# Two seams of an attention and expert kernel: work of the next stage moved ahead of the last work of the one before

### What is the reference?

```python
def attention(x):                                   # x: (4, 512, 512), normalised rows
    x = lax.conv_general_dilated(x, conv_w, (1,), 'SAME', ...) + conv_b   # 3 taps, 512 -> 3*128
    q, k, v = jnp.split(x, 3, axis=-1)              # blocks of 128 tokens
    qh = jnp.einsum('btd,dhe->bthe', q, wq) + bq    # 16 heads of 64; kh, vh alike
    ...
    scores = jnp.einsum('bqhe,bkhe->bhqk', qh * scale, kh)
    p = softmax(where(causal, scores, -1e9))
    o = jnp.einsum('bhqk,bkhe->bqhe', p, vh)
    return (jnp.einsum('bqhe,hed->bqd', o, wo) + bo).reshape(N, L, 128) @ proj_w + proj_b

def experts(x):                                     # 8 experts, 2 of them for each token
    probs = softmax(xt @ gate_w.T)
    top_vals, top_idx = jax.lax.top_k(probs, 2)
    ...
    act = silu(h1) * h3                             # h1, h3: 512 -> 800
    y = weighted sum over the two experts of act @ w2

xn = layernorm(x)
out = x + attention(xn) + experts(xn)
```

### Which lines change?

The first token rows' transpose and split are done inside the front's last attention step, ahead of the eviction of the convolution's last part. The low parts of the fifth to seventh piece of the first expert's weights go from VectorE to GpSimd, and ScalarE's high part of the seventh comes behind its first expert tile. The down part of the last expert tile is emitted after the first eight of the sixteen query and key projections of the back's first batch; the wait for both parts of the last activations comes ahead of those eight. Of these, ScalarE evicts the first two key projections as well as the queries; then it copies the last activations' high part and issues the loads of the next batch's rows, whose transposes come after the 10th, 12th, 14th and 16th projection instead of the 4th, 8th, 12th and 16th. TensorE, ScalarE and VectorE run the back's three batches unrolled.

```diff
--- before.py
+++ after.py
@@ -47,6 +47,7 @@
 NPAD = NE + SPARE
 DUMP = SLOTS
 SBUF_END = 229344
+NEXT_X = ((3, 7, 11, 15), (9, 11, 13, 15))
 
 
 FA, FB = 3 * P, FF - 3 * P
@@ -64,6 +65,7 @@
 TAPS, PROJ = 3, 3
 NO = W * PROJ
 HP = H // 2
+EARLY = HP // 2
 GH = 8
 GP = GH // 2
 STEPS = TPB * H // GH
@@ -446,8 +448,10 @@
                                     self.qkvl[:, 2, blk * P:(blk + 1) * P],
                                     self.pwh[:, 2, half * 512:(half + 1) * 512], self.pwl[:, 2, half * 512:(half + 1) * 512])
             last.then_inc(self.proj_done, 1)
-            if between and not self.first and r < 2 * HP and r % 4 == 3:
-                between(r // 4)
+            if between and not self.first and r < 2 * HP and r in NEXT_X[b == 0]:
+                between(NEXT_X[b == 0].index(r))
+            if not self.first and b == 0 and r == 2 * EARLY - 1:
+                self.last_down()
             if self.first and r >= 2 * HP and r % 2:
                 between((r - 2 * HP) // 2)
 
@@ -470,8 +474,17 @@
                 act.wait_ge(self.proj_done, b * NP + (2 * c + 2))
                 self.nc.scalar.activation(self.qk[:, 1, c, :], self.banks[(2 * c + 1) % 4][:], ACT.Identity,
                                           bias=self.bks[:, c:c + 1]).then_inc(self.k_ready, 1)
-            elif between and c % 2 == 1:
-                between(c // 2)
+            else:
+                if b == 0 and c < EARLY // 2:
+                    act.wait_ge(self.proj_done, 2 * c + 2)
+                    self.nc.scalar.activation(self.qk[:, 1, c, :], self.banks[2 * c + 1][:], ACT.Identity,
+                                              bias=self.bks[:, c:c + 1]).then_inc(self.k_ready, 1)
+                if b == 0 and c == EARLY // 2 - 1:
+                    self.last_hi_aT()
+                if b == 0 and c == EARLY - 1:
+                    self.last_store()
+                if between and 2 * c + 1 in NEXT_X[b == 0]:
+                    between(NEXT_X[b == 0].index(2 * c + 1))
         if self.first:
             for n in range(TPB):
                 between(n)
@@ -480,12 +493,12 @@
 
     def dve_proj(self, dve, b, between):
         v = self.nc.vector
-        for c in () if self.first else range(HP):
+        for c in () if self.first else range(EARLY // 2 if isinstance(b, int) and b == 0 else 0, HP):
             dve.wait_ge(self.proj_done, b * NP + (2 * c + 2))
             v.tensor_scalar(self.qk[:, 1, c, :], self.banks[(2 * c + 1) % 4][:], self.bks[:, c:c + 1], None, ALU.add)\
                 .then_inc(self.k_ready, 1)
-            if between and c % 2 == 1:
-                between(c // 2)
+            if between and 2 * c + 1 in NEXT_X[b == 0]:
+                between(NEXT_X[b == 0].index(2 * c + 1))
         for r in range(2 * TPB):
             dve.wait_ge(self.proj_done, b * NP + (2 * HP + r + 1))
             half = slice((r % 2) * 512, (r % 2) * 512 + 512)
@@ -921,7 +934,7 @@
             if g >= STEPS - 2:
                 a.wait_ge(A.s_done, STEPS)
                 t["hi_first"](a, g - (STEPS - 2))
-            if g == STEPS - 1:
+            if g == STEPS - 2:
                 t["hi_xT"](a, 1)
 
         A.act_steps(a, 0, fill)
@@ -1068,15 +1081,20 @@
         A.dve_conv(d, 0, 2, (A.qkvh, A.qkvl), CONV_BANKS[2])
         d.wait_ge(A.mask_ready, 2)
         A.dve_proj(d, 0, lambda n: A.dve_lo_x(d, TPB + n, n, RING2))
-        A.dve_steps(d, 0, lambda g: A.dve_fill(d, 1, g, (t["qkvh"], t["qkvl"])))
+
+        def fill(g):
+            if g == STEPS - 1:
+                d.wait_ge(A.pT_ready, STEPS)
+                t["turn_x"](d, 1)
+                t["lo_xT"](d, 1)
+            A.dve_fill(d, 1, g, (t["qkvh"], t["qkvl"]))
+
+        A.dve_steps(d, 0, fill)
         d.wait_ge(A.pjb_loaded, 16)
-        t["turn_x"](d, 1)
-        t["lo_first"](d, 0)
+        t["lo_first"](v, 0)
         for n in range(TPB):
             if n == 2:
-                t["lo_first"](d, 1)
-            if n == 3:
-                t["lo_xT"](d, 1)
+                t["lo_first"](v, 1)
             d.wait_ge(A.out_done, n + 1)
             v.tensor_tensor(base[:, n, :], banks[OUT_BANKS[n]][:], A.pjb[:], ALU.add).then_inc(A.out_ready, 1)
 
@@ -1183,11 +1201,11 @@
             a.wait_ge(t["front_out"], TPB)
         hi_part(nc.scalar, i, None if i < FIRST else FIRST % 2, WCOLS).then_inc(hi_split, 1)
 
-    def lo_first(d, i):
-        d.wait_ge(hi_split, i + 1)
-        lo_part(nc.vector, i, None if i < FIRST else FIRST % 2, WCOLS).then_inc(lo_split, 1)
-
-    t.update(hB_done=hB_done, y_done=y_done, y_copied=y_copied, lo_split=lo_split)
+    def lo_first(eng, i):
+        eng.wait_ge(hi_split, i + 1)
+        lo_part(eng, i, None if i < FIRST else FIRST % 2, WCOLS).then_inc(lo_split, 1)
+
+    t.update(act_ready=(actA, actB), hB_done=hB_done, y_done=y_done, y_copied=y_copied, lo_split=lo_split)
     t.update(load_rows=load_rows, hi_xT=hi_xT, turn_x=turn_x, lo_xT=lo_xT, hi_first=hi_first, lo_first=lo_first)
 
     def sync(sp):
@@ -1239,6 +1257,9 @@
             lo_part(g, i, half, slot_at).then_inc(lo_split, 1)
 
 
+        for i in range(4, NPC):
+            pool.wait_ge(lo_split, i)
+            lo_first(g, i)
         pool.wait_ge(lo_split, NPC)
         for stored in t["base_stored"]:
             pool.wait_ge(stored, 16)
@@ -1317,7 +1338,7 @@
         tile(1)
         with pe.Fori(2, EXPERT_TILES) as n:
             tile(n)
-        down(EXPERT_TILES, *place(EXPERT_TILES - 1))
+        t["last_down"] = lambda: down(EXPERT_TILES, *place(EXPERT_TILES - 1))
 
     def scalar(a):
         s = nc.scalar
@@ -1356,16 +1377,16 @@
             if before:
                 store_y(n)
 
-        for i in range(2, NPC):
+        for i in range(2, FIRST):
             hi_first(a, i)
         tile(0, before=False)
+        hi_first(a, FIRST)
         tile(1)
         with a.Fori(2, EXPERT_TILES - 2) as n:
             tile(n)
         tile(EXPERT_TILES - 2, fetch=False)
         tile(EXPERT_TILES - 1, after=False)
-        hi_aT(EXPERT_TILES)
-        store_y(EXPERT_TILES)
+        t["last_hi_aT"], t["last_store"] = lambda: hi_aT(EXPERT_TILES), lambda: store_y(EXPERT_TILES)
 
     def vector(d):
         v = nc.vector
@@ -1412,8 +1433,8 @@
             up_part(n, 1)
             turn_act(n)
 
-        for i in range(2, NPC):
-            lo_first(d, i)
+        for i in range(2, 4):
+            lo_first(v, i)
         tile(0, before=False)
         with d.Fori(1, EXPERT_TILES - 1) as n:
             tile(n)
@@ -1454,6 +1475,10 @@
         with eng.Fori(0, NB - 1) as b:
             body(b, True)
         body(NB - 1, False)
+
+    def unrolled(body):
+        for b in range(NB):
+            body(b, b < NB - 1)
 
     def sync(sp):
         sp.wait_ge(t["y_done"], EXPERT_TILES)
@@ -1539,6 +1564,9 @@
 
         pe.wait_ge(A.zeroed, 4)
         pe.wait_ge(t["lo_split"], NE * NPC + WSPLITS)
+        for ready in t["act_ready"]:
+            pe.wait_ge(ready, EXPERT_TILES)
+        A.last_down = t["last_down"]
 
         def body(b, more):
             A.pe_proj(pe, b, (lambda n: transpose_x(b, n)) if more else None,
@@ -1553,13 +1581,20 @@
 
             pe.wait_ge(A.out_ready, b * TPB + (TPB - 1))
 
-        batches(pe, body)
+        unrolled(body)
 
     def scalar(a):
         def load_xs(b, n):
 
             rows = xn_d[bass.ds((b + 2) * LEN + n * P, P), :]
             a.dma_start(xs[:, n % 2, :], rows).then_inc(xs_loaded[n % 2], 16)
+
+        def last_hi_aT():
+            t["last_hi_aT"]()
+            for n in range(2):
+                load_xs(0, n)
+
+        A.last_hi_aT, A.last_store = last_hi_aT, t["last_store"]
 
         def body(b, more):
             def next_x(n):
@@ -1567,13 +1602,13 @@
                 if n + 2 < TPB:
                     load_xs(b, n + 2)
 
-            if more:
+            if more and b:
                 for n in range(2):
                     load_xs(b, n)
             A.act_proj(a, b, next_x if more else None)
             A.act_steps(a, b, (lambda g: A.act_fill(a, b, g, (A.qkvh, A.qkvl))) if more else None)
 
-        batches(a, body)
+        unrolled(body)
 
     def vector(d):
         v = nc.vector
@@ -1587,7 +1622,7 @@
                 d.wait_ge(res_ready, b * TPB + (n + 1))
                 v.tensor_tensor(res[:, n, :], banks[OUT_BANKS[n]][:], res[:, n, :], ALU.add).then_inc(A.out_ready, 1)
 
-        batches(d, body)
+        unrolled(body)
 
     return sync, gpsimd, tensor, scalar, vector
```

### Where does the old version spend its time?

How to read it: one execution, slowest core, us unless ns; L and a number is a source line. 1 busy time by engine, 2 the same in 40 slices (tenths; PEclk the granted TensorE clock), 3 DMA queues, 4 the chain that set the end, 5 groups by cost and what they waited for, 6 DMA issues and landing times. The chain is left out here.

```text
span 947.5 us, 18094 instructions
## 1 busy us (share of the span) xinstructions
PE 878.5 (93%) x5163; PEld 764.5 (81%) x5164; DVE 698.2 (74%) x1364; ACT 319.3 (34%) x866; POOL 486.7 (51%) x347
## 2 busy tenths in 40 slices
PE   4599899799999999999999999999869999999866
PEld 2378677799999999999999999999757787777655
DVE  6933984987788877888778887788828845983792
ACT  4325564422222222222222222222125634561492
POOL 2603771390932914929149291900017765776675
PEclk9899999999999999999999999999979999999999
DMA  9312546653451632636326363411041125104211
GB/s 340 105 45 90 217 189 256 178 159 96 144 147 44 191 99 71 171 94 191 100 71 169 95 191 100 136 42 44 22 151 39 45 79 189 43 24 140 82 46 67
DMA packets 118575, 111.34 MB, mean 118 GB/s; under 512 B 86608, under 2 KB 91728, under 8 KB 118544
## 3 DMA queue, kind: packets, MB, share of 16 engines
q1 hardware_dynamic: 26352, 65.05, 20.5%
q10 hardware_dynamic: 84912, 22.03, 10.4%
q0 software_dynamic: 7280, 23.86, 7.5%
HBM read 81.03 MB, written 29.88 MB: 117 GB/s over the span
## 5 line engine op out<-in xcount | busy, mean ns | idle before, releaser
L1393 DVE STREAM_TRANSPOSE banks<-act 32x224 f32<-32x224 f32 x624 | 263.9, 423 | 11.4
L87 PE MATMUL bank<-whi,xTh 128*128 x624 | 216.3, 347 | 4.5 <-DVE xTl L1173 4.5
L89 PE MATMUL bank<-whi,xTl 128*128 x624 | 216.1, 346 | 0.0
L88 PE MATMUL bank<-wlo,xTh 128*128 x624 | 215.4, 345 | 0.0
L1138 POOL CAST whi<-shared 128x1536 fp32r<-128x1536 f32 (+2 forms) x49 | 67.6, 1380 | 196.8 <-PE bank L1295 160.4
L1145 POOL TENSOR_TENSOR wlo<-shared,whi 128x1536 fp32r<-128x1536 f32 (+1 forms) x42 | 151.3, 3604 | 3.4
L87 PEld LDWEIGHTS bank<-whi,xTh 128*128 128x128 f32 x624 | 117.7, 189 | 7.7 <-issue 5.6
L88 PEld LDWEIGHTS bank<-wlo,xTh 128*128 128x128 f32 x624 | 117.9, 189 | 2.4
L89 PEld LDWEIGHTS bank<-whi,xTl 128*128 128x128 f32 x624 | 117.6, 188 | 0.7
L87 PE MATMUL bank<-whi,aTh 128*128 x234 | 92.1, 394 | 6.6 <-DVE aTh L1402 6.6
L1328 ACT ACTIVATE aTh<-banks 128x896 fp32r<-128x896 f32 x39 | 35.9, 921 | 177.8 <-DVE banks L1393 177.8
(11 more groups left out here) (277 smaller groups left out, 1615.9 us busy)
## 6 DMA issues: line engine op xcount, KB each, us to landing
shared<-in_experts SPq DMA_DIRECT2D x28, 768.0 KB, 4.5
shared<-in_experts SPq DMA_DIRECT2D x14, 832.0 KB, 4.4
expert_rows<-ysb ACTq DMA_DIRECT2D x39, 256.0 KB, 2.1
xrow<-dispatched_rows ACTq DMA_DIRECT2D x148, 64.0 KB, 2.8
xb<-in_x SPq DMA_DIRECT2D x4, 1024.0 KB, 8.2
first_raw<-in_experts SPq DMA_DIRECT2D x4, 768.0 KB, 8.6
res<-in_x SPq DMA_DIRECT2D x12, 256.0 KB, 4.7
out<-res SPq DMA_DIRECT2D x12, 256.0 KB, 2.2
```

Of the source, the lines that this page charges most:

```text
L87: nc.tensor.matmul(out, hi, rhi, start=first, stop=False)
L88: nc.tensor.matmul(out, hi, rlo, start=False, stop=False)
L89: return nc.tensor.matmul(out, lo, rhi, start=False, stop=last)
L1393: last = v.transpose(aT[32 * j:32 * (j + 1), :, 32 * i:32 * (i + 1)], act[32 * i:32 * (i + 1), :].rearrange("p (c f) -> p c f", c=AC) [:, ...
```

### How long did it take before?

| | before |
|---|---|
| median of 3 runs | 950.05 us (949.71 to 950.39) |
| profiled execution, its own time | 949.02 us |
| its span | 947.5 us |
| PE busy | 878.5 us (93%), 5163 instructions |
| DVE busy | 698.2 us (74%) |
| POOL busy | 486.7 us (51%) |
| ACT busy | 319.3 us (34%) |
| mean granted TensorE clock | 0.982 of full speed |

### What was predicted before the run?

TensorE was taken to bound both seams, so removed waits come off the end. The terms 5 + 3.5 + 2.3 + 2.4 + 0.7 sum to near 14 us, giving 936.0 us, range 932.0 to 942.0.

### Faster or slower?

New time over old: 0.9942, so faster.

The changed kernel took 945.41 us (median of 19 runs, 942.29 to 949.55) against 950.64 us for the kernel before beside it (947.02 to 956.52): a ratio of 0.9942, 95% interval 0.9925 to 0.9958. That is 5.2 us faster, where 14 us were forecast.

A forecast was written before the change was run, and what follows sets the result against it.

The forecast's parts named there:

- The seams: Two places, at the first expert and into the last three batches, where TensorE was taken to be the bound.
- the first one: Both seams: TensorE is busy nearly all the time, so a wait taken away comes off the end unless another engine is late.
- The wait for the last activations: Seam into the last three batches: TensorE's 6.6 us wait for the activations' low part falls to about 1.5, 5 us gained.
- The eight heads under the transposes: Same seam: eight projection heads, 24 matmuls at about 0.23 us, put 5.6 us of work in the activations wait.
- The slow matmuls: After the second seam's two waits: about 18 matmuls lasting 0.63 instead of 0.39 us give back 0.2 us each, 3.5 us.
- the second wait: Second seam: TensorE's 5.3 us wait for the next batch's rows, of which 3 us come back for the third load.
- The loads of the next batch's rows: Second seam: the first two loads, issued earlier, land under the down part; 2.3 of the 5.3 us wait gained.
- The first seam: At the first expert: the 2.4 us wait for the low part of the first rows goes.
- The 2.1 us wait ahead of the second expert tile: First seam: the second wait in that profile row, about 2.1 us, stays.
- The unrolled batches: Back's three batches: unrolling drops register arithmetic and a branch, 0.7 us gained.
- The fear on the other side: Third copy of a batch, new code on three engines, stalls TensorE by say 18 us: 954 us; slower given 0.03.

### Why was the prediction wrong?

The forecast was 936 us, 14 us faster, in a range of 932 to 942; the kernel came to 945.4 us, 5.2 us faster. The seams gave most of what was forecast; the step that failed was the first one, that a wait of TensorE taken away at a seam comes off the end unless another engine is late by then. Apart from the row loads nothing was late at the seams; the time was lost in the stages behind them, which the prediction took as unchanged.

**The main cause.** The change won about 11 us at the two seams by the traces, and about half of it was lost in the three batches of attention that follow, mostly because there VectorE's softmax scales (24 multiplications of probabilities by the reciprocals of their sums) met sums on GpSimd. Each scale reads two SBUF tensors and lasts 1.22 us alone; started while GpSimd adds two SBUF tensors, it waits for that sum and lasts up to 2.48 us. Attention came 10.3 us earlier and GpSimd's first tile only 3.8 us earlier (701.44 against 705.23 us), so the two ran at another offset, and the scales lost 7.3 us in all instead of 2.6 us. The last batch grew from 68.5 to 73.8 us: its scales lost 3.7 instead of 0.3 us, and TensorE's granted clock there fell from 0.98 to 0.91 of full speed. With GpSimd's elementwise work cut to one column in both kernels, the change was worth 12.7 us by the medians (948.31 to 935.62 us). With that work kept and only the scale's second operand moved to PSUM in the last batch, the changed kernel took 941.30 us instead of 945.41, and that batch 69.1 us.

**The wait for the last activations.** Forecast to fall from 6.6 to 1.5 us, it fell to 1.0 us. The eight heads under the transposes worked as argued.

**The slow matmuls.** Forecast: about 18 matmuls behind two waits get back to full speed, 3.5 us. Only the 12 behind the first wait did, about 2.4 us at 0.2 us each; behind the second wait, 4.0 us long, matmuls last 0.63 us again. The 0.63 and 0.39 us are the two levels of the clock, 1.2 and 2.4 GHz, and TensorE had sat idle before each fall. The forecast left 3 us of the second wait in place and still counted the slow stretch behind it as gain.

**The loads of the next batch's rows.** Forecast: 2.3 of 5.3 us gained. The first two loads were under the down part as argued, the third was issued amid the residual rows and waited for, 4.0 us. How much that gained is not clear of noise: in four executions of the kernel before, three of them with edits that leave these loads as they are, the wait was 3.9, 4.3, 5.2 and 5.3 us, and in four such executions of the changed kernel 3.9 to 4.1 us. So it is 0.7 us in the mean and at most 1.3 us, not 2.3. That the loads had been queued behind the residual rows was not so: these were issued from 699.12 us on, the row loads from 698.60.

**The first seam.** Forecast 2.4 us, measured 1.6 us (0.83 us by the trace, in an execution whose front ended 0.8 us later). Under the wait that went lay work of TensorE's own queue, which reads two numbers of the first expert tile into registers until 170.1 us, 0.3 us ahead of that tile's first matmul; the 0.8 us that stayed were taken for part of the wait. The 2.1 us wait ahead of the second expert tile stayed, as forecast.

**The unrolled batches.** Forecast 0.7 us, measured nothing: with the unrolling alone the kernel before took 950.90 against 950.36 us, a ratio of 0.9998 (0.9979 to 1.0016). The fear on the other side, that the third copy would stall TensorE, was empty too.

**What stays open.** Why this offset of attention to GpSimd has more meetings than the old one is only described; other offsets were not tried. How much the scales lose differs between executions: with its back unrolled the kernel before lost 3.4 us and took 70.8 us for the last batch. So the 5.3 us by which that batch grew hold for one pair of executions; with no scale lengthened it took 69.1 to 70.4 us, which leaves 3.4 to 4.7 us to the lengthened scales and the clock that fell with them. These two were not measured apart. For the first batch, which gave back 3.0 us (0.85 of them in slow matmuls at its start), the cause is shown only with GpSimd's work cut: then the change made it 0.3 us longer.

### What carries over to other kernels?

Work moved earlier on one engine changes what it runs beside for the rest of the kernel. Before a gain at a seam is carried to the end, look in the stages behind it for VectorE operations with two SBUF tensors beside GpSimd operations with two SBUF tensors, and price a meeting at the GpSimd operation's remaining time (here up to 1.3 us, 24 chances). Where such an operation lies on the chain that sets a stage's time, putting its smaller operand in PSUM takes it out of the conflict: here all eight multiplications of 128x1024 with one operand in SBUF and one in PSUM lasted 1.22 us, five of them beside GpSimd's sums.

### What was not expected of the hardware?

- GpSimd's add of a per-partition column took 1.57 us on 128x512, longer than its sum of two tensors (1.28 us), and lengthened a VectorE scale that met it by 0.5 us at most (1.70 us), where the sum of two tensors cost the sum's remaining time.
- The other way round such an operation lost as much as a sum: GpSimd's multiplications by a column, 1.57 us alone, took 2.4 to 2.65 us when they started up to 0.25 us after a scale.
